# Five changes of order in a fused cross-attention and mixture-of-experts kernel

### Which function is being tuned?

```python
x = x + cross_attention(layernorm(x), ctx, Wq, Wk, Wv, Wo) + bo   # 8 heads of 64
xt = layernorm(x).reshape(-1, 256)                                # 2048 tokens
gates = softmax(xt @ Wg.T); scores, inds = top_k(gates, 2); scores /= scores.sum()
y = sum over the two chosen experts of score * ((silu(xt @ gate.T) * (xt @ up.T)) @ down.T)
shared = (silu(xt @ Ws_gate.T) * (xt @ Ws_up.T)) @ Ws_down.T
out = x + y + sigmoid(xt @ Wsg.T) * shared
```

### Which lines change?

Only the order of instructions changes; no instruction is added or dropped. On VectorE the bias sum of the second batch entry goes ahead of the statistics of tiles 4 to 7. On ScalarE the activation that brings the Silu table goes from step 14 to step 15, behind `apply2(13)`, and `gap_tanh(0)` ahead of `apply2(12)`. On GpSimd one scatter instead of three stands ahead of the power of tile 14, and three instead of one ahead of that of tile 15. The routing of the first batch is drawn together (`second_best` a step earlier, `choose_second` right behind the residual, `ranks` ahead of `attend(14)`, `weights` right behind the ranks), and that of the second is interleaved otherwise with the shared expert. The last remainder of hs goes ahead of the two sums that apply the shared gate.

```diff
@@ -490,9 +490,9 @@
                     stamp_first(0)
-                    scatter(0, 0, range(0, 3))
+                    scatter(0, 0, range(0, 1))
                 if t == T:
-                    scatter(0, 0, range(3, G4))
+                    scatter(0, 0, range(1, G4))
                 if 1 <= t:
@@ -695,15 +695,15 @@
                     logits(2, quad[:, 1, 0, :])
+                if t == RANKS_AT:
+                    pe.wait_ge(S["consts_set"], 1)
+                    pe.wait_ge(S["shifted"], T)
+                    ranks(0, quad[:, 1, 1, 0:R8 * E])
                 attend(t)
...
                     pe.wait_ge(S["lg_set"], TURNED_AT.index(t) + 1)
-                if t == RANKS_AT:
-                    pe.wait_ge(S["consts_set"], 1)
-                    pe.wait_ge(S["shifted"], T)
-                    ranks(0, quad[:, 1, 1, 0:R8 * E])
                 if t >= 2:
@@ -755,12 +755,13 @@
             turn_xn2(T - 1)
+            shared_in(1, (0,))
             pe.wait_ge(S["x2t_low_set"], T)
             logits(TG - 1, turned[:, 0, :])
-            shared_in(1, (0,))
             pe.wait_ge(S["lg_set"], TG - 1)
+            shared_in(1, (1,))
             turn_logits(TG - 1, turned[:, 1, :])
-            shared_in(1, (1, 2, 3))
+            shared_in(1, (2, 3))
             shared_out(0)
@@ -936,15 +937,16 @@
                     logits_out(TG - 2, quad[:, 1, 0, :])
+                if t == RANKS_AT:
+                    gap_tanh(0)
                 if t >= 2:
                     apply2(t - 2)
+                if t == T - 1:
+                    nc.scalar.activation(silu_seed[:, :], exponent[:, :], ACT.Silu)
                 if t >= T - 3:
...
                     xn2t_out(t - 2)
-                if t == RANKS_AT:
-                    gap_tanh(0)
-                    nc.scalar.activation(silu_seed[:, :], exponent[:, :], ACT.Silu)
                 if t < SPLIT_STEPS:
@@ -986,8 +988,8 @@
             shared_next(2)
+            shared_next(3)
             logits_out(TG - 1, turned[:, 0, :])
-            shared_next(3)
             act.wait_ge(S["lg_set"], TG)
@@ -1138,8 +1140,8 @@
             shift(1)
+            vo_bias(1)
             norm1_var(G4, 2 * G4, norm1_stats(G4, 2 * G4))
-            vo_bias(1)
             sums(1)
@@ -1236,22 +1238,20 @@
                 second = 1 <= t <= T
-                if t == T - 1:
-                    weights(0)
                 if softmax:
...
                     residual(t - 1)
+                if t == RANKS_AT:
+                    choose_second(0)
                 if 3 <= t:
...
                     choose_first(0)
-                if t == RANKS_AT:
                     second_best(0)
-                    choose_second(0)
                 if second:
@@ -1267,6 +1267,7 @@
                     add_regions(0, quad[:, 1, 1, 0:R8 * E])
+                    weights(0)
                     positions(0)
@@ -1307,12 +1308,12 @@
             shared_h(2)
+            shared_h(3)
             logits_read(TG - 1, turned[:, 1, :])
...
             choose_first(1)
-            shared_h(3)
+            shared_h(4)
             second_best(1)
-            shared_h(4)
             choose_second(1)
@@ -1375,10 +1376,11 @@
                     offs.append(weights_at(n - 4 * SJ))
+                if g == NG_FIRST - 1:
+                    hs_rest(NG_FIRST * SJ - 1)
                 for t in range((g - 1) * SG, g * SG):
...
             offs.append(weights_at(W_RING))
-            hs_rest(NG_FIRST * SJ - 1)
             dve.wait_ge(S["we_in"], 16 * WE_PARTS)
```

### What does the profiler show before the change?

One profiled execution on the slowest core, in us unless ns is written; L12 is line 12 of the kernel. 1 busy time (PEld: TensorE's weight loads), 2 busy tenths in 40 slices (PEclk: granted clock), 3 DMA queues, 4 the chain that ended last, 5 costly groups with the idle time before them and its releaser, 6 DMA issues.

```text
span 261.3 us, 6040 instructions
## 1 busy us (share of the span) xinstructions
PE 246.8 (94%) x1804; PEld 230.8 (88%) x1804; DVE 172.4 (66%) x503; ACT 132.4 (51%) x343; POOL 143.1 (55%) x190
## 2 busy tenths in 40 slices
PE   7997999999999999789999979999999999999990
PEld 7896988997998988569999969999999999999990
DVE  0898488896775798449878454555655566336894
ACT  2744446575645644553323406667766766644320
POOL 8713489886464424787777702566656665630000
PEclk9999999999999999999999999999999999999997
DMA  6999990000000019994275634667676542217934
GB/s 235 368 379 384 336 178 3 0 3 0 0 3 0 1 16 337 315 370 175 87 223 190 195 109 142 190 197 203 191 195 187 171 143 84 93 70 250 394 161 161
DMA packets 29302, 44.01 MB, mean 168 GB/s; under 512 B 7083, under 2 KB 22136, under 8 KB 29016
## 3 DMA queue, kind: packets, MB, share of 16 engines
q1 hardware_dynamic: 23080, 26.25, 33.4%
q0 software_dynamic: 3792, 10.43, 10.8%
q10 hardware_dynamic: 2400, 6.97, 7.8%
HBM read 26.99 MB, written 18.77 MB: 175 GB/s over the span
## 4 chain that ended last, share of the span: by engine, by line
PE 81%; DVE 8%; ACT 2%; DMA 2%; issue 2%; POOL 2%; DVEq 0%; SPq 0%; ACTq 0%; POOLq 0%
PE quad L793 16%; PE quad L729 14%; PE result L595 12%; PE quad L574 9%; PE result L801 8%; PE result L743 7%; PE turned L782 4%; PE turned L586 3%; DMA attn_w<-in_wq_t 2%; PE turned L729 2%; DVE x_all L1423 1%; PE quad L548 1%; POOL tokens_by_expert L482 1%; PE result L605 1%; PE result L639 1%
## 5 line engine op out<-in xcount | busy, mean ns | idle before, releaser
L523 POOL DMA_INDIRECT results<-expert_bufs,keep x47 | 45.1, 960 | 37.8 <-ACT expert_bufs L1017 37.8
L793 PEld LDWEIGHTS quad<-expert_bufs,rows 128*128 128x128 f32 x376 | 49.2, 191 | 2.8 <-ACT expert_bufs L1004 0.5
L793 PE MATMUL quad<-expert_bufs,rows 128*128 128x128 f32 x376 | 49.7, 275 | 0.2 <-ACT expert_bufs L1004 0.2
L595 PE MATMUL result<-vo_sb,pt_sb 128*128 128x256 f32 (+1 forms) x160 | 37.7, 382 | 1.0 <-ACT pt_sb L898 0.8
L482 POOL DMA_INDIRECT tokens_by_expert<-rows,pos x32 | 32.1, 1004 | 10.5 <-issue 7.6
L595 PEld LDWEIGHTS result<-vo_sb,pt_sb 128*128 128x128 f32 (+1 forms) x160 | 29.5, 190 | 5.9 <-ACT pt_sb L898 1.3
L1401 DVE TENSOR_TENSOR expert_bufs<-expert_bufs,quad 128x128 f32<-128x128 f32 x47 | 13.5, 287 | 29.4 <-ACT expert_bufs L1010 29.4
L729 PE MATMUL quad<-x2t_high,wsi_high 128*128 128x256 f32 x112 | 32.2, 288 | 0.0
L729 PE MATMUL quad<-x2t_high,wsi_low 128*128 128x256 f32 x112 | 31.6, 282 | 0.0
L729 PE MATMUL quad<-low,wsi_high 128*128 128x256 f32 x112 | 31.3, 279 | 0.0
L801 PE MATMUL result<-we_sb,expert_bufs 128*128 x94 | 28.1, 380 | 0.0
(11 more groups left out here) (202 smaller groups left out, 573.2 us busy)
## 6 DMA issues: line engine op xcount, KB each, us to landing
we_sb<-in_w_expert ACTq DMA_DIRECT2D x4, 1536.0 KB, 8.7
expert_bufs<-tokens_by_expert SPq DMA_DIRECT2D x47, 130.0 KB, 2.4
tokens_by_expert<-filler SPq DMA_DIRECT2D x1, 3968.0 KB, 22.6
tokens_by_expert<-tokens_by_expert SPq DMA_DIRECT2D x16, 130.0 KB
rows<-in_x_t SPq DMA_DIRECT2D x4, 512.0 KB, 10.7
rows<-results SPq DMA_DIRECT2D x4, 512.0 KB, 7.4
we_sb<-results SPq DMA_DIRECT2D x4, 512.0 KB, 8.1
x_all<-in_x SPq DMA_DIRECT2D x3, 512.0 KB, 12.0
```

The source lines that it names most:

```text
L523: pool.indirect_dma_start(results_dram, bass.IndirectOffsetOnAxis(keep[:, t, 0:1].bitcast(U32), 0), ys[:, t % YS_RING, :], None).then_inc( ...
L595: last = mm(result_x, pt_sb[0:KEYS[c], c, :], vo_sb[0:KEYS[c], t // TB, c, :], start=(c == 0), stop=(c == KC - 1))
L793: last = mm(quad[:, 0, t % 2, part * P:(part + 1) * P], w_in[:, t % W_RING, c:c + P], xst[:, t % 2, k, :], start=(k == 0), stop=(k == KD - 1))
```

### How long did it take before?

| | before |
|---|---|
| time, median of 3 runs | 262.94 us (262.93 to 263.36) |
| the profiled execution's own time | 263.26 us |
| its span in the profile | 261.3 us |
| TensorE (PE) busy | 246.8 us, 94% |
| VectorE (DVE) busy | 172.4 us, 66% |
| GpSimd (POOL) busy | 143.1 us, 55% |
| ScalarE (ACT) busy | 132.4 us, 51% |
| mean granted TensorE clock | 0.993 |
| chain that ended last | PE 81%, DVE 8%, ACT 2%, DMA 2%, issue 2%, POOL 2% |

### What was predicted before the run?

TensorE, busy nearly the whole span, bounds the kernel; its path gains about 4.9 us, but the scatters' path allows 2.6 + 1.1 = 3.7, counted as 3.4 after new waits: 259.5 us, between 258.4 and 261.3.

### Did it help?

Change in run time: -0.73%.

| | before | after |
|---|---|---|
| time, median | 263.23 us (20 executions on the same chip) | 261.38 us (20 executions) |
| ratio after to before | | 0.9927, 95% interval 0.9911 to 0.9942 |
| range of the compared executions | 262.8 to 264.7 us | 259.7 to 263.4 us |
| profiled execution: time, span | 263.26, 261.3 us | 261.02, 259.1 us |
| TensorE busy; mean granted clock | 246.8 us (94%); 0.993 | 247.5 us (96%); 0.986 |

What follows compares the result with a forecast made beforehand.

Steps and rivals of the forecast that it cites:

- the bias sum frees 1.6 us: Bias sum moved up: the fold is freed by 1.7 us, but later reciprocal square roots leave 1.6 us.
- two paths end at the first gathered tile: Start of experts: TensorE's path and the scatters' path meet there; experts start 3.7 us earlier at most.
- TensorE's waits for the rows whose powers queue behind scatters, for the probabilities behind the Silu table load and for the last remainder of the rows go: Around the last steps: of TensorE waits of 1.0, 0.8 and 0.9 us, 2.1 us kept as gain.
- TensorE's own path: TensorE's work up to the experts, beside the scatters' path: gains about 4.9 us.
- a longer VectorE step: second_best lengthens VectorE's step 13: `picked` arrives about half a microsecond after TensorE asks for it, ahead of attend(14).
- moving up the last remainder of hs: TensorE's wait for the last remainder of hs: 1.2 us, counted into the gain of TensorE's path.
- the expert loop keeps its length: From the start of the experts on: the expert loop and the tail keep their length.
- all new waits: Start of experts: something lost in new waits, so 3.4 us counted of 3.7 at most.

### Why the time fell less than predicted

The time fell by 1.85 us, from 263.23 to 261.38, where 3.4 us were forecast (262.94 to 259.5; 0.3 us of the miss is only that the kernel before took 263.23 us when it was measured again). What brought the gain: the expert loop starts earlier. With the bias sum alone moved up, the kernel takes 261.58 us and everything behind it moves 1.6 us earlier; with the routing, Silu and scatter order alone it takes 261.70 us, as the scatters start 1.27 us earlier. What took part of it back: TensorE now outran the scatters, stood 1.73 us for the first gathered rows, and soon behind that its granted clock fell to 0.50 for three microseconds. The expert loop, from its first gathered tile to its end, took 74.25 us instead of 72.40.

- That the bias sum frees 1.6 us, and not the whole 1.7 that TensorE had waited for it, because the square roots and the fourth tile's remainder come later: the size is right. Alone it moved the first scatter by 1.64 and the first expert tile by 1.62 us, or 1.7 to 1.8 when the later start of that execution is taken off; no run shows the reason given for less than the whole wait.
- That two paths end at the first gathered tile, and the scatters, 1.0 us earlier by the routing and 1.6 by the bias sum, decide: right. The load of the rows came 2.85 us earlier where 2.6 were forecast, the rows had waited 1.1 us for TensorE before, and the first tile was taken 3.96 us earlier where at most 3.7 were forecast. With 0.2 us off for the earlier start of the traced execution these are 2.7 and 3.8.
- That TensorE's waits for the rows whose powers queue behind scatters, for the probabilities behind the Silu table load and for the last remainder of the rows go: right, all three vanished (1.0, 0.8 and 0.9 us). TensorE's own path up to its stand moved from 155.92 to 150.26, 5.7 us where 4.9 were forecast. The waits themselves account for 4.8 of it and the earlier start for 0.2; the other 0.7 is not accounted for.
- That a longer VectorE step makes `picked`, the table of chosen experts that TensorE counts ranks from, half a microsecond late: 0.80 us measured, but the closeness is in part luck. One VectorE operation ahead of it took 0.92 us instead of 0.29, which the forecast did not hold (see below); without those 0.63 us the wait would have been about 0.2, an estimate from these figures.
- That moving up the last remainder of hs (the hidden rows of the shared expert) gives TensorE 1.2 us: true for its wait, but worth nothing to the time. With that edit alone undone the first tile was taken at 152.22 instead of 151.99, all of it a later start of that execution, and the kernel took 260.49 us.
- That the expert loop keeps its length: this is the step that failed. From the first gathered tile to the end of the loop it took 74.25 us instead of 72.40. With 28 matmuls of no use in the stand it took 73.28 and the clock stayed at 1.00; with the stand cut to 0.25 us by putting the hs remainder back it took 72.85. So of the 1.85 us lost, 1.0 to 1.4 belong to the clock and the other 0.5 to 0.9 do not. About 0.5 of that is the second tile: its rows land behind those of the first, so that TensorE waits another 0.74 us (with the hs remainder back) where it had waited 0.24 us for ScalarE before; the 0.4 us that the run with the useless matmuls loses beyond this stay open. The prediction had left 0.3 us for all new waits. Its own figures held the stand, with TensorE's path 4.9 us shorter and the rows at most 3.7 us earlier, but it did not ask what a stand of more than a microsecond does to TensorE after it.

The forecast of 259.5 us is close to what the kernel does when the clock holds. Of the 19 executions compared, 6 had a mean granted clock of 0.991 or more, with a median of 260.0 us; 13 had 0.981 to 0.988, with a median of 261.65. The execution left out, at 0.982, belongs to the slower group too. In the kernel before, the 11 executions beside the experiments had 0.992 to 0.997 and lay within 0.4 us of each other. That the clock is the whole difference between the two groups is not shown: with the hs remainder back, one execution of six had a span of 259.7 us at a clock of 0.993, against 258.0 to 258.1 in three others. What delays such an execution stays open; no trace of one is at hand.

### What carries over to other kernels?

When an engine is made faster than the transfer that feeds its next stage, the wait does not only stop the gain: on TensorE it can cost more than its length, since the work behind it may run at half speed. Here the 1.73 us stand was followed by a loss of 1.0 to 1.4 us in work that had not changed. Add up the gain on each path to a meeting point and find the one that ends last; an edit that gains only on the other path gives nothing, as the hs remainder did. Where the other path has time to spare, leave it in a place that splits the stand in two, or fill the stand with harmless matmuls: both kept the clock at 1.00 in the profiled executions here. Gains on the path that ends last did add up (1.6 and 2.1 us alone, 3.96 together at the first gathered tile); what took part of them back came behind the meeting point, in a stretch that had been taken to keep its length. And take off what two traces differ by at their start before a few tenths are read as gain.

### What did the runs show of the hardware?

The granted clock fell between 152.5 and 153.0, after a stand of 1.73 us and 0.44 us of work, while TensorE stood a second time, for 0.72 us. It did not fall in the kernel before, where the stand was 1.24 us; nor where stands of 1.24, 0.25 and 0.74 us had 3.1 us of work between the first two; nor where one of 0.67 us came alone, with the first stand filled. It was back at 1.00 at 156.5, after TensorE had been busy since 153.15. The Trainium skill (TensorE: Matmul & The Clock Gate, section "What's actually happening") lists two states of the clock gate, 1.2 and 2.4 GHz; the trace agrees, with 0.50 over the whole of one window and 1.00 in the undisturbed ones.

A VectorE comparison was slowed threefold while GpSimd worked. The timeline of the kernel after, as a second reason for the late `picked`:

```profile
97.49 1.22 POOL L445 TENSOR_TENSOR probs<-probs,srec 128x616 f32<-128x616 f32 x1 [3.61 <-DVE srec L1129]
97.93 0.92 DVE L1192 TENSOR_TENSOR oh<-eq,pick 128x128 f32<-128x128 f32 x1
98.89 0.29 DVE L1210 TENSOR_TENSOR picked<-oh 128x128 bf16<-128x128 f32 x1
99.33 0.22 PE L656 MATMUL quad<-picked,earlier 128*128 128x128 bf16 x1 [0.80 <-DVE picked L1210]
```

The comparison on L1192 takes 0.29 us in its other executions in this trace, and in all four of the trace before. Here it starts inside GpSimd's normalization and ends 0.14 us behind it (98.85 against 98.71). In all the traces that have the new routing order (the kernel after, the stand filled, hs put back, the routing order alone) it starts 0.43 or 0.44 us into that operation and takes 0.92 or 0.93 us; in the two with the old order it does not meet it and takes 0.29. The Trainium skill (SBUF — State Buffer, section "SBUF: two separate sides") says that a VectorE operation with two operands in SBUF and a GpSimd operation that reads SBUF exclude each other for the whole instruction. The traces agree that the overlap goes with the delay, but not that any overlap does: in the kernel before, a VectorE multiplication of the same size with two operands in SBUF (L1185) ran from 99.94 to 100.23 inside a GpSimd operation of 0.66 us and took its 0.29 us. So the mechanism is not shown.
